# Weight splitting moved from GpSimd to VectorE, the gates' turn one unit earlier, and bursts of TensorE products at five stage borders

**Profiler page.** The page is one execution under the profiler, slowest core; times in us unless marked ns, Lnnn a source line. Parts: engine busy times, 40 slices in busy tenths (PEclk is TensorE's granted clock), DMA queues, the critical chain, the costliest instruction groups (busy, mean ns, idle before and its releaser), DMA issues.

```text
span 1885.5 us, 31139 instructions
## 1 busy us (share of the span) xinstructions
PE 1757.6 (93%) x11860; PEld 1013.8 (54%) x11860; DVE 1323.8 (70%) x2440; ACT 1354.4 (72%) x1807; POOL 49.2 (3%) x37
## 2 busy tenths in 40 slices
PE   4899889999998999989979999999999999997898
PEld 4688633333334788768855444444444444435687
DVE  5877652200003777759979899999999999934798
ACT  5788746898986888755543577877887787885554
POOL 2300000400000000000000000000000000000000
PEclk9999887999998999979985899999999999998999
DMA  4353000311011111142200000001000100100222
GB/s 139 105 209 90 23 12 1 118 62 46 1 46 45 51 52 51 51 144 70 67 12 0 2 2 2 2 2 35 2 2 2 52 2 2 52 2 1 74 62 67
DMA packets 46319, 83.07 MB, mean 44 GB/s; under 512 B 5360, under 2 KB 16752, under 8 KB 46192
## 3 DMA queue, kind: packets, MB, share of 16 engines
q1 hardware_dynamic: 45040, 80.95, 13.3%
q10 hardware_dynamic: 1152, 0.31, 0.1%
HBM read 64.99 MB, written 16.25 MB: 43 GB/s over the span
## 4 chain that ended last, share of the span: by engine, by line
PE 56%; DVE 23%; issue 14%; ACT 5%; DMA 1%; DVEq 1%; SPq 0%; ACTq 0%
PE PS L409 16%; DVE PM L1212 15%; PE PS L422 12%; PE PS L566 7%; PE PS L553 7%; PE PS L647 2%; PE PS L575 2%; PE PS L459 2%; PE PS L557 1%; PE PS L384 1%; DVE HS L1009 1%; ACT SCR L880 1%; PE PS L368 1%; ACT SCR L871 1%; PE PS L486 1%
## 5 line engine op out<-in xcount | busy, mean ns | idle before, releaser
L1212 DVE TENSOR_REDUCE PM<-PS 128x1 f32<-128x512 f32 x1024 | 620.0, 682 | 16.1 <-PE PS L647 10.8
L880 ACT ACTIVATE SCR<-PS 128x1024 f32<-128x1024 f32 x512 | 523.3, 1025 | 139.5 <-PE PS L553 139.1
L553 PE MATMUL PS<-STK,STK 32*128 32x512 f32 (+1 forms) x1664 | 392.7, 484 | 7.2 <-ACT SCR L871 4.2
L647 PE MATMUL PS<-STK,STK 32*128 32x512 f32 x1024 | 383.0, 515 | 9.1 <-DVE PM L1212 3.9
L409 PE MATMUL PS<-XS,WS 128*128 128x512 f32 x1536 | 383.8, 400 | 2.1 <-ACT XN L816 1.3
L575 PE MATMUL PS<-SCR,VA 128*32 128x256 f32 (+1 forms) x4096 | 327.1, 391 | 12.4 <-DVE OS L1164 9.7
L1009 DVE TENSOR_TENSOR HS<-XN,HS 128x512 fp32r<-128x512 f32 x384 | 269.5, 720 | 95.5 <-ACT HS L807 89.5
L409 PEld LDWEIGHTS PS<-XS,WS 128*128 128x128 f32 x1536 | 297.6, 194 | 68.9 <-ACT XN L816 3.3
L553 PEld LDWEIGHTS PS<-STK,STK 32*128 32x128 f32 x1664 | 154.0, 183 | 323.8 <-issue 194.3
L422 PE MATMUL PS<-HS,WS 128*128 128x512 f32 x1152 | 291.2, 397 | 19.7 <-DVE HS L1009 9.9
L807 ACT CAST HS<-XN 128x512 fp32r<-128x512 f32 x384 | 231.3, 622 | 103.6 <-DVE XN L1005 103.5
(11 more groups left out here) (130 smaller groups left out, 901.4 us busy)
## 6 DMA issues: line engine op xcount, KB each, us to landing
GB<-gate_rows SPq DMA_DIRECT2D x128, 256.0 KB, 3.2
WS<-split_experts SPq DMA_DIRECT2D x16, 768.0 KB, 7.6
split_experts<-WS SPq DMA_DIRECT2D x8, 1024.0 KB, 5.9
WS<-split_experts SPq DMA_DIRECT2D x8, 1024.0 KB, 7.5
split_experts<-STAGE SPq DMA_DIRECT2D x8, 768.0 KB, 3.7
W<-in_L_ffn_w SPq DMA_DIRECT2D x16, 256.0 KB, 6.6
W<-in_L_ffn_W SPq DMA_DIRECT2D x8, 256.0 KB, 3.5
W<-in_L_ffn_W SPq DMA_DIRECT2D x8, 128.0 KB, 3.9
```

The costliest lines, as they stand in the source:

```text
L553: ins = pe.matmul(PS[:, bank + i, 0:width], STK[1][rows(j), hg, kb * P:(kb + 1) * P], STK[0][rows(j), hg, q0:q0 + width], start=True, stop ...
L647: pe.matmul(PS[:, 5 + turn % 3, :], STK[0][j, hg, q0:q0 + P], STK[1][j, hg, i * QT:(i + 1) * QT], start=True, stop=True).then_inc(q["mps"], 1)
L880: nc.scalar.activation(prob[:, k % 2, 2 * part:2 * part + 2, :], PS[:, 2 * part:2 * part + 2, :], ACT.Exp, scale=SCALE1).then_inc(q["ex"], 1)
L1212: v.tensor_reduce(PM[:, (k % HG) * BPT + quarter, i:i + 1], PS[:, 5 + turn[1] % 3, :], AX_X, ALU.max).then_inc(q["mused"], 1)
```

**Starting point.**

- median of the runs: 1886.94 us
- the profiled execution's own time: 1887.33 us
- its span: 1885.5 us
- busy: TensorE, VectorE, ScalarE, GpSimd: 93%, 70%, 72%, 3%
- mean granted TensorE clock: 0.948
- granted clock, 600 to 606, 606 to 612, 612 to 618 us (ffn0b begins): 0.64, 0.50, 0.50
- granted clock, 222 to 226, 226 to 231.6, 231.6 to 240 us (attn0 begins): 1.00, 0.52, 0.71
- chain of waits: TensorE, VectorE, issue, ScalarE: 56%, 23%, 14%, 5%

**Task.**

```python
x = x + 0.5 * ffn0(layernorm(x)); x = x + attn0(layernorm(x)); x = x + 0.5 * ffn0(layernorm(x))
x = x + 0.5 * ffn1(layernorm(x)); x = x + attn1(layernorm(x)); x = x + 0.5 * ffn1(layernorm(x))
# an expert layer: router -> softmax -> top 2 of 8 experts, all 8 computed and weighted with gates
h = gelu(x @ w1[e] + b1[e])                # ffn0, hidden 512
h = silu(gate) * up                        # ffn1, gate, up = x @ W1[e], 256 each
out = sum_e gate[e] * (h @ w2[e])
```

**Patch.** VectorE makes the second parts of experts 1 to 7 in ffn0a (three between the second parts of the tokens, four around unit 2), and waits for the early constants only after that first stretch; GpSimd keeps one subtraction and casts the first parts of experts 4 to 7 as they arrive. ScalarE takes the square root after two casts instead of three. In every expert stage TensorE turns the gates before `hidden(3)` instead of after it, and ScalarE copies them at the head of unit 3. In five of the six stages (not ffn0a) TensorE runs 24 products of 128x128 by 128x512 bf16 into PSUM bank 7, which nobody reads, in front of the transpositions.

```diff
-        BURST, TURN_BURST = 16, 2
+        BURST, TURN_BURST, BORDER_BURST = 16, 2, 24
...
             def turn(L, use):
 
                 q = s[L]
+                if L != "ffn0a":
+                    burst(7, BORDER_BURST)
                 for g in range(NQ + 1):
                     if g < NQ:
                         pe.wait_ge(q["xn"], g + 1)
...
                 hidden(0)
                 for u in range(1, NU + 1):
+                    if u == GATES_AT:
+                        turn_gates()
                     if u < NU:
                         hidden(u)
-                    if u == GATES_AT:
-                        turn_gates()
...
                 if L == "ffn0a":
-                    for e in range(BY_SCALAR - 1):
-                        first_weights(e)
+                    first_weights(0)
+                    first_weights(1)
                 act.wait_ge(s_var, STAGE[L])
                 nc.scalar.activation(SD[:, :], VE[:, :], ACT.Sqrt).then_inc(s_sd, 1)
                 if L == "ffn0a":
-                    first_weights(BY_SCALAR - 1)
+                    first_weights(2)
+                    first_weights(3)
...
                 for u in range(NU):
                     e = u % E
+                    if u == GATES_AT:
+                        turned_gates()
                     for c in range(C):
...
-                        if u == GATES_AT and c == 1:
-                            turned_gates()
...
+                def second_weights(e):
+
+                    if e < BY_SCALAR:
+                        v.wait_ge(s_whi, e + 1)
+                    else:
+                        v.wait_ge(s_wlink, e - BY_SCALAR + 1)
+                    v.wait_ge(q["ws"], e)
+                    v.tensor_tensor(second[:, e, :], raw0[:, e, :], first[:, e, :].bitcast(F32), ALU.subtract).then_inc(q["ws"], 1)
+
+                for g in range(NQ):
+                    second_parts(g)
+                    if L == "ffn0a" and g + 1 < NQ:
+                        second_weights(g + 1)
                 if L == "ffn0a":
                     v.wait_ge(s_early, DMA * NEARLY)
-                for g in range(NQ):
-                    second_parts(g)
                 route_languages()
                 route_first()
                 unit(0)
                 route_second()
                 unit(1, gates=True)
+                if L == "ffn0a":
+                    second_weights(4)
+                    second_weights(5)
                 unit(2)
+                if L == "ffn0a":
+                    second_weights(6)
+                    second_weights(7)
                 unit(3)
...
-            for e in range(BY_SCALAR):
-                pool.wait_ge(s_whi, e + 1)
-                pool.tensor_tensor(second[:, e, :], raw0[:, e, :], first[:, e, :].bitcast(F32), ALU.subtract).then_inc(s["ffn0a"]["ws"], 1)
+            pool.wait_ge(s_whi, 1)
+            pool.tensor_tensor(second[:, 0, :], raw0[:, 0, :], first[:, 0, :].bitcast(F32), ALU.subtract).then_inc(s["ffn0a"]["ws"], 1)
+            for e in range(BY_SCALAR, E):
+                pool.wait_ge(s_w[e], 2 * DMA)
+                pool.tensor_copy(first[:, e, :], raw0[:, e, :]).then_inc(s_wlink, 1)
             pool.wait_ge(s_early, DMA * NEARLY)
...
-            pool.wait_ge(s_gate, 1)
-            for e in range(BY_SCALAR, E):
-                pool.wait_ge(s_w[e], 2 * DMA)
-                pool.tensor_copy(first[:, e, :], raw0[:, e, :]).then_inc(s_wlink, 1)
-                pool.wait_ge(s_wlink, e - BY_SCALAR + 1)
-                pool.tensor_tensor(second[:, e, :], raw0[:, e, :], first[:, e, :].bitcast(F32), ALU.subtract).then_inc(s["ffn0a"]["ws"], 1)
```

More of the change, by code:

```diff
@@ L356, in _, with burst @@
             pe.wait_ge(s_early, DMA * NEARLY)
+            def burst(bank, products):
+                for _ in range(products):
+                    pe.matmul(PS[:, bank, :], MASK[:, 0, :], MASK[:, 1, :].unsqueeze(1).broadcast_to([P, BPT, P]),
+                              start=True, stop=True, skip_group_check=True)
             def turn(L, use):
                 q = s[L]
+                if L != "ffn0a":
+                    burst(7, BORDER_BURST)
                 for g in range(NQ + 1):
@@ L461, in expand @@
                 ins.then_inc(done, 1)
[L463 to L466, removed]
             def first_stack(L, u):
@@ L1062, in finish @@
                     v.tensor_tensor(x, x, PS[:, 2, :], ALU.add).then_inc(q["bdone"], 1)
+                raw0 = experts(W, *SHAPE[0])[0]
+                first, second = (experts(WS[:, i, :], *SHAPE[0])[0] for i in range(2))
+                def second_weights(e):
[9 more added lines that the diff above has]
+                        second_weights(g + 1)
                 if L == "ffn0a":
                     v.wait_ge(s_early, DMA * NEARLY)
-                for g in range(NQ):
-                    second_parts(g)
                 route_languages()
```

**Effect.** Change in run time: -1.4%.

The changed kernel took 1868.47 us, median of four runs (1867.09 to 1868.57); the kernel before, run beside it, gave 1886.75, 1886.94, 1897.91 and 1899.91. The ratio is 0.9864, with a 95% interval of 0.9824 to 0.9903. The time lies in the range forecast (1860 us, 1847 to 1874), but a large loss in attn0 hides in it.

The account below looks back on a forecast made before the run. It took the kernel to be bound, where the change acts, by waits, not TensorE's peak; 5 + 4.6 + 13.8 + 8.4 = 31.8 us, less 5, gave 1860 us, range 1847 to 1874.

Parts of the forecast that it names:

- Start of the first expert stage: First expert stage: square root one cast earlier, stretched VectorE operations shorter; first transposition near 18 instead of 23.10 us, 5 us.
- Behind it: First expert stage after its first transposition: 11.3 us of stretching goes, 5.5 us of subtractions come onto VectorE; 4.6 us counted.
- the 5.5 forecast: First expert stage: four subtractions of about 1.4 us each come onto VectorE, 5.5 us.
- 24 products fit into the gaps: Stage borders, before the transpositions: 24 full-array products take 5.5 us and fit into TensorE gaps of about 6.
- the forecast's way to a slower kernel: Five borders: clock falls during bursts, 24 products take 11 us, 24 us given back, 13.8 lost; 1893 us; slower 0.03.
- The full clock then holds through the borders: After the bursts TensorE keeps full clock: 3 us at each of three expert borders, 2.4 at two attention borders, 13.8 us.
- Gates: Three expert stages: turn no longer behind unit 3's products, gate rows and VectorE's first take about 2.8 us earlier; 8.4 us.
- 5 us off for overlaps and a clock that falls a little later: Whole kernel: 5 us taken off the summed gains for overlaps and a clock that falls a little later anyway.
- the sum before the deduction: Whole kernel: 5 + 4.6 + 13.8 + 8.4 = 31.8 us gained, before 5 are taken off.

**Why the prediction was right, and where it missed.**

**The main cause.** The kernel became faster because TensorE starts and restarts sooner: VectorE is no longer held up by GpSimd's subtractions, and the gates are turned ahead of unit 3. Without the five bursts these two together, which no run took apart, brought the kernel from 1886.9 to 1862.0 us in the one of two groups into which its runs fall, the short form, and from 1899.3 to 1873.9 in the other, the long form: 25 us. The five bursts add about 6 us on top, form against form (1862.0 to 1856.4, one run; 1873.9 to 1868.3), but in nine of ten runs the changed kernel is in its long form, against 17 of 32 before. The two forms differ in attn0, where TensorE drops to half clock as the scores begin: in the traces it stays there 24 us (326 to 327 us from the first score product to the next stage) or 51 to 55 us (338 to 340 us).

**Start of the first expert stage, 5 us expected.** Right. The first transposition moved from 23.10 to 18.04 us. The square root follows two casts instead of three, and the VectorE operations on 128x16 elements that took 2.01 and 2.26 us take 0.17 us each now that GpSimd subtracts once and is done before they start.

**Behind it, 4.6 us expected.** Right in mechanism, too small: the stage gave 13.4 us in all, so 8.3 behind the start. VectorE's four weight subtractions took 5.1 us (2.56 and 2.55 for two each), close to the 5.5 forecast, and the second parts went back from 18.21 us for ten to 2.49 for four. What the forecast's sum left out is the clock: between units 3 and 6 the kernel before was at 1.2 GHz twice for 3.4 us, where twelve products took up to 4.43 us instead of 2.88, and the changed kernel was not. By an estimate from these rows that is some 3 us of the 3.7 that the forecast lacked. The Trainium skill's page "SBUF — State Buffer", section "Who interferes with whom", says that a VectorE instruction with two SBUF inputs contends with a GpSimd instruction that reads SBUF. By that rule GpSimd's casts contend as well as its subtractions, and the trace agrees: with GpSimd casting, VectorE's first weight subtraction took 2.06 us and the next, beside smaller GpSimd work, 1.43; those with GpSimd at rest took 1.28 each.

**24 products fit into the gaps.** Right. They took 5.34 us at every border, in gaps of 5.75 to 6.72, and 0.57 to 1.54 us of waiting was left. They did not run at half clock, so the forecast's way to a slower kernel did not happen.

**The full clock then holds through the borders, 3 us at each expert border and 2.4 at each attention border, 13.8 in all.** This step held for the first attention border alone. Against the profile of the changed kernel without bursts, the five parts gave 2.4 (attn0's head), 1.2, 1.6, 1.2 (attn1) and 1.2 us, 7.5 in all. With the bursts alone added to the kernel before, the same parts gave 2.5, 1.7, 4.5, 1.4 and 1.9 us, 12.0 in all: bursts and earlier gates share part of their gain, most of it in ffn1a. At the border to the second expert stage the clock was at 2.4 GHz for some 3 us behind the first transposition and back at 1.2 GHz from 606 us on: the last 16 router products took 3.23 us in the chain of waits before and after.

**Gates, 2.8 us in each of three stages, 8.4 in all.** Right in mechanism, somewhat small and uneven in its parts: without any burst the three stages shortened by 1.5, 4.0 and 4.9 us, 10.4 in all. The DMA wait for the gate rows stood in the chain of waits for 3.5, 5.1 and 5.1 us in the three stages, in the kernel before and in the one with the bursts alone; in the two profiles with the earlier turn it is in none. In ffn1a the gain overlaps with that of the burst: 4.0 us for the one, 4.5 for the other, 5.6 for both. Another 1.2 us went from attn1 without any burst there, which the forecast did not have and no run explains.

**5 us off for overlaps and a clock that falls a little later.** This is the step that failed most. The gains were 32.5 us, the sum before the deduction 31.8, so nothing of the 5 us was needed, as ffn0a and the gates gave more than their terms and the borders less; and in attn0's scores 13.8 us were lost between the two profiled executions, a term the forecast lacked. Right total, wrong parts: that the time fell within the range is in part luck. The forecast also took one profile of the kernel before for the kernel, whose runs lie in two groups 12.4 us apart. Form against form the change is worth 31.0 us (1899.3 to 1868.3) and, by one run, 30.5 us (1886.9 to 1856.4).

**What decides the form.** Shown: it is not the position in the execution alone. The stretch was 325.95 us with the scores beginning at 265.41 us and attn0's burst left out, and 338.0 us with them beginning at 264.88 us and no burst at all; with 6 us of work put ahead it was long in the traced run and, by their times, in six of the other seven. Shown too, by that second trace: the burst is not needed for the long form. Counted, by the times: with attn0's burst in the changed kernel, as it is or moved by 6 us, 16 of 18 runs are long, without it 2 of 9 of the changed kernels; with the burst and 18 further products in TensorE's later wait of 4.63 us, three of four runs lay at 1855.5 to 1859.3 us and one at 1866.6. So the products ahead of the scores seem to shift the odds, and not simply by their number; how they do it is not shown. The Trainium skill's page "TensorE: Matmul & The Clock Gate", section "The HAM clock gate", calls the activity window "free-running" and the outcome run-variable; by that rule one program can meet it at different phases, and the two groups of the kernel before, with nothing changed between its runs, agree. That the burst sets the phase was not tried. What spread the ten runs of the kernel before with only the bursts added over 1885.5 to 1895.3 us stays open too; the fastest of them is the traced one, and it had the long stretch (338.1 us), so there the time does not show the form.

**What to carry to other kernels.**

A burst of idle products at a border is worth only as long as the real products behind it keep the clock up: here 5.3 us of burst bought 3 to 4 us of full clock behind the first transposition of an expert stage, and the one ahead of attn0 seems to have shifted the odds of a half-clock stretch of over 50 us some 50 us later; measure each border by itself, and leave out the one that loses (without attn0's burst the median of four runs was 1858.5 us, 10 less). Run the kernel before often enough to see whether its times form groups, and compare group with group. VectorE work with two SBUF inputs is cheap with GpSimd at rest and dear beside it (second parts of 0.69 us by themselves, ten in 18.21 us beside GpSimd): seven subtractions moved onto VectorE made VectorE's path shorter.

**What the runs showed of the hardware.**

In the changed kernel TensorE stayed at the 1.2 GHz level for 54.6 us while it was busy for 53.65 of them, with score products over 32 rows and value products into 32 columns; eight value products took 1.87 us there and 1.00 us at 2.4 GHz. The stretch was 24 us long in three of the eight traces and 51 to 55 us in five, and nothing between. In attn1 the clock was at 1.2 GHz for 61 to 65 us in every one of the eight traces, from 8 to 11 us ahead of its first score product on, with TensorE busy for 58.87 of 64.80 us in the kernel before. In the kernel with the later wait filled, the fall behind the scores' start came although the clock had been at 2.4 GHz without a break for the 18.6 us before them.
